# Expert rows carry their destination as an integer, and the scatter of results reads it from the loaded row tile

## The chip, the cores and the metric

One NeuronCore of a Trainium2 chip runs the whole program. The metric is device time in microseconds of one execution. Five engines run their own instruction streams and meet at semaphores: TensorE (PE), VectorE (DVE), ScalarE (ACT), GpSimd (POOL) and SyncE (SP), which here only issues transfers.

## The reference

The layer is an attention block and a mixture of experts, each with a residual and a layer norm. The input is 16 sequences of 512 tokens of width 128.

```
x = layernorm(x + attention(x))                      # 16 heads of width 8, latent width 64, causal
logits = x @ w_gate                                  # 8 experts
top_logits, sel = top_k(logits, 2); probs = softmax(top_logits)
h = silu(x @ w1[e]) * (x @ w3[e])                    # 128 -> 256, for each expert e
y = h @ w2[e]                                        # 256 -> 128
x = layernorm(x + sum over the token's 2 experts of probs * y)
```

Only the two chosen experts of a token matter, so the kernel sorts tokens by expert, works on tiles of 128 rows of one expert, and puts each result row back where its token's share is expected.

## The kernel before

The program has two stages. Until about 751 us it works through the 16 sequences: attention, the first layer norm, and the routing. For each sequence VectorE writes into `image` a row of 130 numbers for each token and choice: 128 values that GpSimd copies in, the share (column `E`) and the destination (column `E + 1`, line 1199), a row number of the DRAM tensor `expert_results`. It is stored as an fp32 number. GpSimd scatters these rows into `expert_rows` in DRAM, sorted by expert (line 663). Rows that fill a tile up come from `padding`, whose destination `NOWHERE` lies past the end, so that the scatter drops them.

The second stage, 144 jobs (`JOBS`; the first 104 are of sequences 0 to 11), does one tile of 128 rows each. Every engine's order is written out by hand, by the job number n:

- SP, `load_rows(n)`: waits, reads the tile's first row from the plan in SBUF (`value_load`, line 464), and issues the transfer of 128 rows into buffer n mod 8 of `rows` (line 465). The wait (line 463) is for the scaling of job n - 8 on ScalarE, the last reader of that buffer before the change. SP's queue is in order; in it stand also the stores of padding (line 459, ahead of the loads of jobs 70 to 77), the loads of results (line 471) and the stores of the output (line 476).
- TensorE, `job(n)`, in this order: transpose the rows of job n + 2 (line 918, into `attn`, after which ScalarE copies them to SBUF, line 1048), the first product of job n (line 924), the transposes of the hidden values of job n - 1 (line 935), the second product of job n - 2 (line 942). So the transpose for job n + 4 stands directly before the work that ends in job n's second product.
- ScalarE: silu of job n (line 1052), and for job n - 2 the result times its share, which is read from `rows` (line 1058, into `res`). Before it writes `res` it waits for the scatter of the job eight earlier.
- VectorE: for job n first the cast of the destinations to integers, `res_to<-rows` (line 1380), after a wait for the scatter of job n - 8, which still reads `res_to`; then the product of gate and hidden (line 1383), then the copy for job n - 1 (line 1387).
- GpSimd: waits for the scaling and for the cast, and scatters 128 result rows into `expert_results` (line 689). The scatters of `expert_rows` for the last two sequences stand among them, one ahead of each of the jobs 35 to 42 and 50 to 57.

From job 115 on the final sums and norms of the first 12 sequences stand among the jobs, a sequence every 2.4 jobs. After the last job come those of the last four.

In the names of the trace `q_stack` and `k_stack` are also `res`, the gate and the hidden values, which lie in the memory of the finished attention; `maxs` and `score` are the PSUM tiles of the products.

Of the kernel before, what the change touches and what calls it, by code (L numbers as in the profile page):

```python
# [6 lines left out]
INT32 = mybir.dt.int32  # L7
UINT32 = mybir.dt.uint32
# [4 lines left out]
P = 128  # L13
# [29 lines left out]
def wait(eng, sem, value):  # L43

    if not isinstance(value, int) or value > 0:
        eng.wait_ge(sem, value)


def wait_apart(eng, sem, value, passed):


    if not isinstance(value, int):
        eng.wait_ge(sem, value)
        eng.sem_inc(passed, 1)
    elif value > 0:
        eng.wait_ge(sem, value)
# [10 lines left out]
def build(nc, hidden, Wq, Wk_down, Wv_down, q_to_latent, v_up, Wout, w_gate, w1, w3, w2, out):  # L67
    B, T, E = hidden.shape
# [24 lines left out]
    NOWHERE = float(4 * TOKENS)  # L93
    FC = F // P
    XR, YR, TR, AHEAD = 8, 8, 4, 2
# [3 lines left out]
    y_dram = nc.dram_tensor("expert_results", (TOP * TOKENS, E), FP32, kind="Internal").ap()  # L99
# [13 lines left out]
    with ctx:  # L113
        def sb(name, shape, dt=FP32):
            return ctx.enter_context(nc.sbuf_tensor(name, shape, dt))
# [4 lines left out]
        def sem(name):  # L120
            return ctx.enter_context(nc.semaphore(name))

        def sems(name, n):
            return [sem(f"{name}{i}") for i in range(n)]
# [47 lines left out]
        image = sb("image", [P, TT, TOP, ROW])  # L172
# [8 lines left out]
        dest = sb("dest", [P, TT, TOP])  # L181
# [27 lines left out]
        padding = sb("padding", [P, ROW])  # L209
# [3 lines left out]
        rows = sb("rows", [P, XR, ROW])  # L213
# [3 lines left out]
        hid = job_room[:, 2 * T:3 * T].rearrange("p (v f) -> p v f", v=2)  # L217
        hidT = job_room[:, 3 * T:4 * T].rearrange("p (v c t) -> p v c t", v=2, c=FC)
        res = q_stack[2][:].rearrange("p g t -> p (g t)").bitcast(FP32)[:, 0:YR * E].rearrange("p (n e) -> p n e", n=YR)
        res_to = sb("res_to", [P, YR], UINT32)  # L220
        stats2 = sb("stats2", [P, TT, 6])
        mean_var2 = sb("mean_var2", [P, B, TT, 2])
        log_var2 = sb("log_var2", [P, B, TT])
# [23 lines left out]
        s_passed_pool, s_passed_dve, s_passed_pe = sem("pool_passed"), sem("dve_passed"), sem("pe_passed")  # L247
        s_w = sem("weights_loaded")
        s_const = sem("constants_made")
# [53 lines left out]
        s_ro = sem("row_step")  # L303
# [13 lines left out]
        s_h = sem("hidden_ready")  # L317
# [2 lines left out]
        s_jht = sem("hidden_transposed")  # L320
        s_hc = sem("hiddenT_copied")
        s_y = sem("result_ready")
        s_to = sem("destination_made")
        s_yc = sem("result_scaled")
        s_scat = sems("result_scattered", YR)
        s_l = sems("results_loaded", NB)
# [31 lines left out]
        def job_rounds(n):  # L358
            return 16 * (n // XR + 1)
# [7 lines left out]
        def final_at(n, start):  # L367

            return [b for b in range(HIDDEN) if FIRST_B + start + int(PACE * b) == n]
# [25 lines left out]
        def ones_in_stack(eng, i):  # L395

            eng.memset(k_stack[i][:].rearrange("p g t -> p (g t)").bitcast(FP32), BF16_ONES).then_inc(s_zero[i], 1)
# [4 lines left out]
        def _(sp):  # L402
# [57 lines left out]

            def load_rows(n):

                wait(sp, s_yc, n - XR + 1)
                row = sp.value_load(job_row[0:1, n:n + 1], min_val=0, max_val=SPARE)
                sp.dma_start(rows[:, n % XR, :], xs_dram[bass.ds(row, P), :]).then_inc(s_x[n % XR], 16)

# [11 lines left out]
            def step(b):  # L478
# [12 lines left out]
                if not b.exists and prev.exists:  # L491
                    sp.wait_ge(s_pl, PLAN)
                    sp.wait_ge(s_sct, TT * TOP * 16 * CHUNKS[0][1])
                    sp.wait_ge(s_pad, 16 * (X + 1))
                    for n in range(XR):
                        load_rows(n)
# [68 lines left out]
        def _(pool):  # L565
# [29 lines left out]
            pool.memset(ones_x[:], 1.0).then_inc(s_const, 1)  # L595
            pool.memset(padding[:], 0.0).then_inc(s_const, 1)
            pool.wait_ge(s_const, 13)
            pool.memset(padding[:, E + 1:E + 2], NOWHERE).then_inc(s_const, 1)
            ones_in_stack(pool, 0)

            def step(b):
# [41 lines left out]
            def normalize_heads(b):  # L643

                wait_apart(pool, s_rl[b.buf], 16 * (b.round + 1), s_passed_pool)
                wait_apart(pool, s_num[b.buf], 16 * (b.round + 1), s_passed_pool)
                wait_apart(pool, s_op, b.num, s_passed_pool)
                pool.tensor_tensor(headsT[:], numer[:], rden_all[:], ALU.mult).then_inc(s_ht, 1)

            def double_image(b):  # L650

                pool.wait_ge(s_x1, b.num + 1)
                wait(pool, s_sct, TT * TOP * 16 * b.num)
                pool.tensor_copy(image[:, :, 0, 0:E], x1[:, b.num])
                pool.tensor_copy(image[:, :, 1, 0:E], x1[:, b.num]).then_inc(s_im, 1)

            def scatter(b, n):

                if n == 0:
                    wait_apart(pool, s_rows, b.num + 1, s_passed_pool)  # L660
                    wait_apart(pool, s_im, b.num + 1, s_passed_pool)
                i, j = n // TOP, n % TOP
                pool.indirect_dma_start(  # L663
                    out=xs_dram, out_offset=bass.IndirectOffsetOnAxis(ap=row_i[:, i, j:j + 1], axis=0),
                    in_=image[:, i, j, :], in_offset=None).then_inc(s_sct, 16)

            def add_results(b):

                pool.wait_ge(s_l[b % NB], TOP * 16 * (b // NB + 1))
                wait(pool, s_a2, b - RB + 1)  # L670
                pool.tensor_tensor(yy[:, b % RB], ya[:, b % NB, 0], ya[:, b % NB, 1], ALU.add).then_inc(s_a1, 1)
# [3 lines left out]
            for n in range(JOBS):  # L675
                if n == 2:
                    double_image(NEAR)
                if n == 12:
                    normalize_heads(LAST)
                if 35 <= n < 35 + TT * TOP:  # L680
                    scatter(NEAR, n - 35)
                if n == 46:
                    double_image(LAST)
                if 50 <= n < 50 + TT * TOP:
                    scatter(LAST, n - 50)
                u = n % YR
                wait_apart(pool, s_yc, n + 1, s_passed_pool)
                wait_apart(pool, s_to, n + 1, s_passed_pool)
                pool.indirect_dma_start(out=y_dram, out_offset=bass.IndirectOffsetOnAxis(ap=res_to[:, u:u + 1], axis=0),  # L689
                                        in_=res[:, u, :], in_offset=None, bounds_check=TOP * TOKENS - 1,  # L690
                                        oob_is_err=False).then_inc(s_scat[u], 16)
                for b in final_at(n, 5):
                    add_results(b)
# [412 lines left out]
        def _(dve):  # L1106
# [82 lines left out]
            def place_shares(b):  # L1189

                n = PLACE * b.num
                dve.wait_ge(s_odds, b.num + 1)
                dve.tensor_scalar_add(odds1[:], odds[:, b.num % 2], 1.0).then_inc(s_ro, 1)
                dve.wait_ge(s_ro, n + 4)
                wait(dve, s_sct, TT * TOP * 16 * b.num)
                dve.reciprocal(image[:, :, 0, E], odds1[:]).then_inc(s_ro, 1)
                dve.wait_ge(s_ro, n + 5)
                dve.tensor_tensor(image[:, :, 1, E], odds[:, b.num % 2], image[:, :, 0, E], ALU.mult).then_inc(s_ro, 1)
                dve.tensor_copy(image[:, :, :, E + 1], dest[:]).then_inc(s_ro, 1)
                dve.wait_ge(s_ro, n + 7)  # L1200
                dve.tensor_scalar_add(dest[:], dest[:], float(T)).then_inc(s_ro, 1)
                dve.wait_ge(s_ro, n + 8)
                dve.tensor_copy(row_i[:], row_f[:]).then_inc(s_rows, 1)
# [108 lines left out]
            def step(b):  # L1312
                prev, nxt, far, done = b.plus(-1), b.plus(1), b.plus(2), b.plus(-2)
                for g in quads_of(b):
                    mb, mg = (b.plus(1), g + 1) if g + 1 < QUADS else (b.plus(2), 0)
                    ob, og = (b, g - 2) if g >= 2 else (b.plus(-1), g + QUADS - 2)
                    for m in range(MB):
# [14 lines left out]
                        if (g, m) == (2, 1) and done.exists:  # L1332
                            rank(done)
                            place_rows(done)
                            place_shares(done)
# [36 lines left out]
            def job(n):  # L1372

                v, back = n % 2, n - 1
                if n < JOBS:
                    w = n % YR
                    if n >= YR:
                        dve.wait_ge(s_scat[w], job_rounds(n) - 16)
                    dve.wait_ge(s_h, n + 1)
                    dve.tensor_copy(res_to[:, w:w + 1], rows[:, w, E + 1:E + 2]).then_inc(s_to, 1)  # L1380
                    dve.wait_ge(s_g, n + 1)
                    wait(dve, s_jht, n - 1)
                    dve.tensor_tensor(hid[:, v, :], gate[:, v, :], psH[:, v, F:2 * F], ALU.mult).then_inc(s_m, 1)  # L1383
                if back >= 0:
                    dve.wait_ge(s_jht, back + 1)
                    wait(dve, s_y, back - 1)
                    dve.tensor_copy(hidT[:, 1 - v].rearrange("p c t -> p (c t)"), psT[:, 1 - v, 0:F]).then_inc(s_hc, 1)
# [71 lines left out]
            for n in range(JOBS + 1):  # L1459
# [27 lines left out]
                if n == 33:  # L1487
                    place_shares(NEAR)
# [4 lines left out]
                if n == 48:  # L1493
                    place_shares(LAST)
# [43 lines left out]
```

## Time and profile before

| | |
|---|---|
| median of 3 runs | 1047.74 us (1045.08 to 1054.46) |
| the profiled execution, its own time | 1051.4 us |
| its span | 1049.7 us |
| granted TensorE clock, mean | 0.915 |
| first stage, to about | 751 us |
| transposes of the 144 jobs | 751.3 to 1017.0 us |
| after the last job's transpose | 33 us |

The page gives busy time per engine, busy share by slice, and the chain of work that ended last. The rows further down add views of the trace: windows (busy time of each engine in a stretch, with the number of instructions in brackets), timelines (start, length, engine, line, and in square brackets how long the engine sat idle before and for whom), waits, and pieces of the chain (start, length, what).

### The profile page before, as it was taken

Reading aid. Unit: us, or ns where it says so; the run is one execution under the profiler, and the core shown is the slowest. Engines: PE = TensorE matmul, PEld = TensorE weight load, DVE = VectorE, ACT = ScalarE, POOL = GpSimd, SP = SyncE. Lnnn points to the kernel's source line nnn. Section 1 sums busy time; section 2 is a strip of 40 time slices with the busy share of each in tenths; the row PEclk is TensorE's granted clock in tenths of the full one; section 3 lists DMA queues with packets and bytes.
Section 4 is the critical chain, followed back from the end, with each engine's and each line's share of the span. In section 5 each row is a group of like instructions: output and inputs, shape, how many; then the busy total and the mean of one; then the engine's idle time right before and its main releaser. Section 6 shows DMA issues by size and latency. Waiting matters only on the chain.

```text
span 1049.7 us, 23501 instructions
## 1 busy us (share of the span) xinstructions
PE 878.2 (84%) x7527; PEld 447.9 (43%) x7527; DVE 732.5 (70%) x1827; ACT 600.6 (57%) x1357; POOL 547.1 (52%) x714
## 2 busy tenths in 40 slices
PE   3568879888888798888888888889899999999980
PEld 1223334334344344443433434332366655666550
DVE  2578668878787988788877888755257555555993
ACT  1117656656576676565665756556345544555576
POOL 3104324654555646545455455564355577657763
PEclk9959989989899999898988999977599999999995
DMA  4445368365464563554636636121322223325665
GB/s 112 108 73 140 114 137 236 119 141 144 110 149 135 132 155 126 137 134 123 135 123 136 155 100 149 57 65 46 101 79 74 71 86 98 88 79 138 174 178 171
DMA packets 123446, 126.71 MB, mean 121 GB/s; under 512 B 22940, under 2 KB 103330, under 8 KB 120256
## 3 DMA queue, kind: packets, MB, share of 16 engines
q1 hardware_dynamic: 114624, 108.28, 40.3%
q0 software_dynamic: 8704, 16.93, 4.8%
q8 instruction: 65, 1.06, 0.5%
q14 instruction: 53, 0.43, 0.1%
HBM read 59.66 MB, written 65.75 MB: 119 GB/s over the span
## 4 chain that ended last, share of the span: by engine, by line
PE 52%; DVE 16%; POOL 8%; DMA 7%; issue 7%; ACT 7%; SPq 2%; ACTq 0%; DVEq 0%; POOLq 0%
PE attn L801 11%; DVE part_max L1210 9%; PE maxs L924 9%; PE maxs L749 6%; PE score L942 5%; PE score L724 4%; PE misc L866 4%; DMA k_stack<-parts_k 4%; ACT probs L998 4%; POOL expert_rows L663 3%; POOL probs L620 2%; PE maxs L935 2%; PE misc L844 2%; PE misc L819 1%; PE misc L870 1%
## 5 line engine op out<-in xcount | busy, mean ns | idle before, releaser
L998 ACT ACTIVATE probs<-score 128x512 f32<-128x512 f32 x640 | 364.2, 599 | 254.3 <-PE score L724 250.8
L1210 DVE TENSOR_REDUCE part_max<-maxs 128x8 f32<-128x1024 f32 x320 | 385.9, 1219 | 142.1 <-PE maxs L776 139.3
L620 POOL TENSOR_SCALAR_AFFINE_SELECT probs<-probs 128x512 f32<-128x512 f32 (+1 forms) x320 | 175.3, 548 | 321.0 <-ACT probs L998 319.6
L749 PE MATMUL maxs<-k_stack,q_stack 48*128 48x512 bf16 (+3 forms) x1024 | 220.5, 321 | 61.6 <-DVE part_max L1210 42.6
L724 PE MATMUL score<-q_stack,k_stack 51*128 51x512 bf16 (+3 forms) x1024 | 254.4, 318 | 17.7 <-ACT probs L998 11.3
L801 PE MATMUL attn<-probs,v_aug 128*32 128x512 f32 (+3 forms) x2048 | 220.0, 506 | 3.9 <-DVE heads_out L1322 2.3
L689 POOL DMA_INDIRECT expert_results<-q_stack,res_to x144 | 141.5, 982 | 99.3 <-ACT q_stack L1058 46.2
L749 PEld LDWEIGHTS maxs<-k_stack,q_stack 48*128 48x128 bf16 x1024 | 74.6, 97 | 230.2 <-issue 117.9
L774 PE MATMUL maxs<-ahead,rows_of 64*128 64x256 bf16 (+1 forms) x640 | 157.9, 267 | 0.0
L924 PE MATMUL maxs<-w,k_stack 128*128 x288 | 151.3, 607 | 0.8 <-ACT k_stack L1048 0.6
L663 POOL DMA_INDIRECT expert_rows<-image,row_i x128 | 126.6, 989 | 26.3 <-issue 25.0
L776 PE MATMUL maxs<-ahead,rows_of 64*128 64x128 bf16 (+1 forms) x640 | 130.5, 215 | 0.0
L724 PEld LDWEIGHTS score<-q_stack,k_stack 51*128 51x128 bf16 x1024 | 71.5, 95 | 69.5 <-ACT probs L998 55.4
L1052 ACT ACTIVATE k_stack<-maxs 128x256 f32<-128x256 f32 x144 | 55.0, 382 | 62.9 <-PE maxs L924 62.6
L942 PE MATMUL score<-w2s,k_stack 128*128 x576 | 90.3, 280 | 0.0
L1058 ACT ACTIVATE q_stack<-score,rows 128x128 f32<-128x128 f32 x144 | 52.9, 367 | 54.4 <-PE score L942 51.9
L935 PEld LDWEIGHTS maxs<-ident,k_stack 128*128 128x128 f32 x288 | 39.5, 141 | 89.4 <-DVE k_stack L1383 50.1
L942 PEld LDWEIGHTS score<-w2s,k_stack 128*128 128x128 f32 x576 | 76.1, 193 | 3.5 <-issue 3.2
L1383 DVE TENSOR_TENSOR k_stack<-k_stack,maxs 128x256 f32<-128x256 f32 x144 | 60.6, 421 | 24.0 <-ACT k_stack L1052 22.8
L776 PEld LDWEIGHTS maxs<-ahead,rows_of 64*128 64x128 bf16 x640 | 62.7, 103 | 25.9 <-issue 7.8
L1380 DVE CAST res_to<-rows 128x1 uint32<-128x1 f32 x144 | 21.6, 150 | 71.9 <-PE maxs L924 63.8
L801 PEld LDWEIGHTS attn<-probs,v_aug 128*32 128x32 f32 x2048 | 43.1, 113 | 48.7 <-issue 38.1
(163 smaller groups left out, 1068.0 us busy)
## 6 DMA issues: line engine op xcount, KB each, us to landing
heads<-heads_out SPq DMA_DIRECT2D x64, 256.0 KB
q_stack<-parts_q SPq DMA_DIRECT2D x32, 384.0 KB, 6.1
k_stack<-parts_k SPq DMA_DIRECT2D x32, 384.0 KB, 8.9
rows<-expert_rows SPq DMA_DIRECT2D x144, 65.0 KB
probs<-expert_results SPq DMA_DIRECT2D x32, 256.0 KB, 3.4
parts_q<-q_parts SPq DMA_DIRECT2D x16, 384.0 KB, 2.5
parts_k<-k_parts SPq DMA_DIRECT2D x16, 384.0 KB, 2.5
x<-_attn_hidden_states_dram SPq DMA_DIRECT2D x16, 256.0 KB, 3.1
```

Source lines behind the costliest of these rows:

```text
L620: pool.affine_select(out=blocks, in_=blocks, compare_op=ALU.is_ge, fill=0.0, base=0, pattern=pattern, channel_multiplier=-1).then_inc(s_tr ...
L663: pool.indirect_dma_start(out=xs_dram, out_offset=bass.IndirectOffsetOnAxis(ap=row_i[:, i, j:j + 1], axis=0), in_=image[:, i, j, :], in_of ...
L689: pool.indirect_dma_start(out=y_dram, out_offset=bass.IndirectOffsetOnAxis(ap=res_to[:, u:u + 1], axis=0), in_=res[:, u, :], in_offset=Non ...
L724: return pe.matmul(bank[:, c0:c0 + T - P * j], ks[lo:lo + R, HP * g + pr, P * j:P * j + P], qs[lo:lo + R, HP * g + pr, P * j:T], start=sta ...
L749: pe.matmul(bank[:, c0:c0 + P * (i + 1)], qs[lo:lo + MAX_ROW, HP * g + pr, P * i:P * i + P], ks[lo:lo + MAX_ROW, HP * g + pr, 0:P * (i + 1 ...
L774: pe.matmul(cols, rows_of[lo:lo + HALF, 0], ahead[lo:lo + HALF, 0:n], start=False, stop=True, skip_group_check=True)
L776: last = pe.matmul(cols[:, :, HALF:P], rows_of[lo:lo + HALF, 1], ahead[lo:lo + HALF, 0:n, 0:HALF], start=False, stop=True, skip_group_chec ...
L801: last = pe.matmul(attn[CT * q:CT * (q + 1), P * j:T], v_aug[:, b.buf, v0:v0 + CT], src, start=j == 0, stop=j == TT - 1)
L924: pe.matmul(psH[:, v, :], rowsT[:, n % TR, :], w13[:, bass.ds(expert[n], 1), :].rearrange("p o f -> p (o f)"), start=True, stop=True).then ...
L942: last = pe.matmul(psY[:, v, 0:E], hidT[:, v, c, :], w2_rows[:, :, c, :].rearrange("p o e -> p (o e)"), start=c == 0, stop=c == FC - 1)
L998: act.activation(probs[:, g % 2, k, :], score[:, k % 2], ACT.Exp).then_inc(s_exp, 1)
L1210: dve.tensor_reduce(part_max[:, kind, :, at:at + 4], maxs[:, (g * MB + m) % 2].rearrange("p c (i t) -> p c i t", t=P), AX.X, ALU.max)\
```

## The change

The destination is stored as an int32 in `image` and in `padding`, in the same column. The cast among the jobs, its tile `res_to` and its semaphore go. The scatter of results takes its row numbers from the loaded tile, `rows[:, u, E + 1]`, read as uint32. A buffer of `rows` is therefore read until the scatter of its job has landed, so `load_rows(n)` now waits for the scatter of job n - 8.

```diff
-        res_to = sb("res_to", [P, YR], UINT32)
+        rows_to = rows[:, :, E + 1:E + 2].bitcast(UINT32)
...
             def load_rows(n):
 
-                wait(sp, s_yc, n - XR + 1)
+                if n >= XR:
+                    sp.wait_ge(s_scat[n % YR], job_rounds(n) - 16)
                 row = sp.value_load(job_row[0:1, n:n + 1], min_val=0, max_val=SPARE)
...
-            pool.memset(padding[:, E + 1:E + 2], NOWHERE).then_inc(s_const, 1)
+            pool.memset(padding[:, E + 1:E + 2].bitcast(INT32), NOWHERE).then_inc(s_const, 1)
...
                 wait_apart(pool, s_yc, n + 1, s_passed_pool)
-                wait_apart(pool, s_to, n + 1, s_passed_pool)
-                pool.indirect_dma_start(out=y_dram, out_offset=bass.IndirectOffsetOnAxis(ap=res_to[:, u:u + 1], axis=0),
+                pool.indirect_dma_start(out=y_dram, out_offset=bass.IndirectOffsetOnAxis(ap=rows_to[:, u], axis=0),
...
-                dve.tensor_copy(image[:, :, :, E + 1], dest[:]).then_inc(s_ro, 1)
+                dve.tensor_copy(image[:, :, :, E + 1].bitcast(INT32), dest[:]).then_inc(s_ro, 1)
...
                 if n < JOBS:
-                    w = n % YR
-                    if n >= YR:
-                        dve.wait_ge(s_scat[w], job_rounds(n) - 16)
-                    dve.wait_ge(s_h, n + 1)
-                    dve.tensor_copy(res_to[:, w:w + 1], rows[:, w, E + 1:E + 2]).then_inc(s_to, 1)
                     dve.wait_ge(s_g, n + 1)
```

On SP's queue no instruction moves; what changes is the semaphore that the load of the plan's entry waits for. Before, from the load of job 8 on:

```order
L464 TENSOR_LOAD job_row [waits result_scaled]
L464 ISA x2
L465 ISA
L465 DMA rows<-expert_rows 128x130
L464 TENSOR_LOAD job_row [waits result_scaled]
```

And now:

```order
L464 TENSOR_LOAD job_row [waits result_scattered0]
L464 ISA x2
L465 ISA
L465 DMA rows<-expert_rows 128x130
L464 TENSOR_LOAD job_row [waits result_scattered1]
```

The semaphores `result_scattered0` to `7` rise when the scatter of a job has landed. Everything behind this load on SP's queue waits with it.

On VectorE one instruction of three goes from each job. Before, at jobs 11 and 12:

```order
L1380 CAST res_to<-rows 128x1 [waits hidden_ready,result_scattered3]
L1383 TENSOR_TENSOR k_stack<-k_stack,maxs 128x256 [waits hidden_transposed,gate_made]
L1387 COPY k_stack<-maxs 128x256 [waits result_ready,hidden_transposed]
L1380 CAST res_to<-rows 128x1 [waits hidden_ready,result_scattered4]
L1383 TENSOR_TENSOR k_stack<-k_stack,maxs 128x256 [waits hidden_transposed,gate_made]
```

And now (the lines are those of the changed kernel):

```order
L1377 TENSOR_TENSOR k_stack<-k_stack,maxs 128x256 [waits hidden_transposed,gate_made]
L1381 COPY k_stack<-maxs 128x256 [waits result_ready,hidden_transposed]
L1377 TENSOR_TENSOR k_stack<-k_stack,maxs 128x256 [waits hidden_transposed,gate_made]
```

VectorE no longer waits for a scatter there; GpSimd's scatters keep their places and wait for the scaling alone.

## Rows read from the trace of the kernel before

**Rows 1.** The page: shares of the chain by engine.

```profile
PE 52%; DVE 16%; POOL 8%; DMA 7%; issue 7%; ACT 7%; SPq 2%; ACTq 0%; DVEq 0%; POOLq 0%
```

**Rows 2.** Windows: stretch, length, busy PE PEld DVE ACT POOL, clock, DMA share, GB/s.

```profile
901.00:926.00 25.00, 25.00 (x139) 16.98 (x139) 14.00 (x46) 13.75 (x46) 14.81 (x16) 1.00 0.28 80
...
976.00:1001.00 25.00, 22.95 (x114) 14.14 (x114) 23.65 (x100) 14.62 (x47) 19.55 (x19) 1.00 0.58 167
1001.00:1026.00 25.00, 20.13 (x100) 12.24 (x98) 20.48 (x89) 17.69 (x52) 16.47 (x16) 1.00 0.55 158
...
1017.00:1050.00 33.00, 6.78 (x37) 4.36 (x35) 14.77 (x70) 23.67 (x63) 11.74 (x11) 0.66 0.55 159
```

**Rows 3.** Windows of line 918 alone, one transpose a job; PE busy (x), PEld (x), clock.

```profile
751.00:801.00 50.00, 8.15 (x27) 4.14 (x27) 0.93 0.27 78
801.00:951.00 150.00, 23.11 (x83) 12.05 (x83) 0.99 0.29 82
951.00:1017.00 66.00, 9.26 (x34) 4.83 (x34) 1.00 0.62 178
```

**Rows 4.** Timeline, two jobs of the quiet stretch.

```profile
924.15 0.27 PE L918 MATMUL attn<-ident,rows 128*128 128x128 f32 x1
...
925.39 0.15 DVE L1380 CAST res_to<-rows 128x1 uint32<-128x1 f32 x1 [0.53 <-PE maxs L924]
...
925.74 0.42 DVE L1383 TENSOR_TENSOR k_stack<-k_stack,maxs 128x256 f32<-128x256 f32 x1 [0.19 <-ACT k_stack L1052]
925.79 0.27 PE L918 MATMUL attn<-ident,rows 128*128 128x128 f32 x1
```

**Rows 5.** Pieces of the chain: a scaling, SP's load after it, a load to its landing.

```profile
887.72 0.38 ACT q_stack L1058
...
888.82 0.34 SPq L465
...
895.66 1.89 DMA rows<-expert_rows
```

**Rows 6.** Timeline, from the transpose of job 77 to the scatter of job 73.

```profile
897.59 0.33 PE L918 MATMUL attn<-ident,rows 128*128 128x128 f32 x1
...
899.61 0.37 ACT L1058 ACTIVATE q_stack<-score,rows 128x128 f32<-128x128 f32 x1 [0.28 <-PE score L942]
...
900.75 0.97 POOL L689 DMA_INDIRECT expert_results<-q_stack,res_to  x1 [1.15 <-ACT q_stack L1058]
```

**Rows 7.** Pieces of the chain: scatters, from GpSimd's start to the landing.

```profile
847.05 3.04 DMA expert_rows<-image,row_i
...
878.75 2.32 DMA expert_results<-q_stack,res_to
...
953.29 2.21 DMA expert_results<-q_stack,res_to
```

**Rows 8.** Pieces of the chain: a load in the last stretch.

```profile
978.29 4.16 DMA rows<-expert_rows
```

**Rows 9.** Timelines of the first jobs: the scatter and the transpose that meet, and a later transpose.

```profile
767.18 1.00 POOL L689 DMA_INDIRECT expert_results<-q_stack,res_to  x1 [4.21 <-ACT q_stack L1058]
768.00 0.27 PE L918 MATMUL attn<-ident,rows 128*128 128x128 f32 x1
799.79 0.27 PE L918 MATMUL attn<-ident,rows 128*128 128x128 f32 x1
```

**Rows 10.** Timeline of GpSimd where row scatters stand among the jobs.

```profile
830.46 0.98 POOL L689 DMA_INDIRECT expert_results<-q_stack,res_to  x1 [0.30 <-ACT q_stack L1058]
...
833.01 0.98 POOL L689 DMA_INDIRECT expert_results<-q_stack,res_to  x1 [0.30 <-DVE res_to L1380]
```

**Rows 11.** Timeline of ScalarE around its table loads.

```profile
814.74 1.28 ACT L1088 ACT_TABLE_LOAD   x1
...
817.64 0.28 ACT L1048 ACTIVATE k_stack<-attn 128x128 f32<-128x128 f32 x1
```

**Rows 12.** View of line 689: lengths of GpSimd's scatters, least, median and most (ns).

```profile
L689 POOL DMA_INDIRECT expert_results<-q_stack,res_to x144: 964/971/1262, 762.0 to 1026.4; - x144
```

More of the change, by code:

```diff
@@ L322, in build @@
         s_y = sem("result_ready")
-        s_to = sem("destination_made")
         s_yc = sem("result_scaled")
```

## The prediction

> **What bounds the kernel now.** I read the page's chain first, then windows over the jobs, then single jobs, then what each transfer takes. Over the whole program TensorE holds half of the chain [rows 1]; the change leaves the first stage alone but for two small writes that now make integers (the memset of `padding`, the store in `image`; same size, no cost), so only the 144 jobs matter. In their quiet stretch TensorE is busy for all of 25.00 us, at the full clock of 2.4 GHz, while VectorE is at 14 us and GpSimd at 15 [rows 2]. Two transposes of neighbouring jobs start at 924.15 and 925.79 [rows 4]: a job costs 1.64 us there, and TensorE is the bound. Elsewhere it is slower: 83 jobs in 150 us (1.81 each), then 34 in 66 us (1.94), where VectorE is at 23.65 of 25 us because the final sums stand among the jobs [rows 2, 3].
>
> **The cast that goes.** It takes 0.15 us and ends before the gate is there; the product behind it starts when ScalarE delivers [rows 4]. In the quiet stretch its removal buys nothing: the cover is the wait for the gate, and under that TensorE. Only in the last stretch can it count, 34 x 0.15 = 5.1 us at most, if VectorE stays the bound there. The wait for the scatter ahead of it goes too, but ScalarE has the same wait ahead of its result, so that order stays.
>
> **GpSimd.** One wait fewer per scatter; the scatter starts after the scaling in any case. The shortest of 144 scatters took 964 ns and the median 971 [rows 12]: if all of the excess came from VectorE's casts, 144 x 0.007 = 1.0 us would be won, beside other work. I take zero. The Trainium skill (SBUF — State Buffer, Two separate sides) has a rule by which it would be more: VectorE copies from SBUF to SBUF can lock GpSimd out of the port pair with which it writes descriptors. By that rule some scatters would come down from several us; the trace does not agree, with a median 7 ns above the least. Where the scatter reads its row numbers (a stride of 130 numbers, not 8) no row shows by itself; between nothing and the 0.3 us by which the longest scatter exceeds the median [rows 12], I take zero, since a number per partition is read either way.
>
> **The wait that is added.** This is the term that decides. A load into a buffer had to wait for the scaling of the job eight earlier; now it waits until that job's scatter has landed. That closes a loop through the buffers of `rows`. Start at the transpose of job n + 4. TensorE then does the rest of that step, whose last product is that of job n; ScalarE scales it, GpSimd starts its scatter: 900.75 - 897.59 = 3.16 us, in a step that had just waited for a load [rows 6]. The scatter lands 2.32 us after GpSimd's start [rows 7]. SP then reads the plan and issues: from the scaling's end at 887.72 + 0.38 = 888.10 to 888.82 is 0.72 us [rows 5]. The load of job n + 8 lands 1.89 us later, and its transpose starts at 897.59, 0.04 us after 895.66 + 1.89 [rows 5, 6]. Sum: 3.16 + 2.32 + 0.72 + 1.89 + 0.04 = **8.13 us from the transpose of job n + 4 to that of job n + 8**, so four jobs take at least 8.13 us, 2.03 each. TensorE's own work for four is 4 x 1.64 = 6.56 us [rows 4]. Before, the loop left SP at the scaling, not at the landing: 8.13 less 2.32 and less some 0.77 to GpSimd's start (900.75 - 899.61 - 0.37, rows 6) is 5.04 us, under 6.56, and the loads were hidden. Now the loop is longer by 1.6 us than what hid it. A queue that is short of time by latency, not by work, does not catch up, so each group of four jobs pays it.
>
> Three stretches, by rows 3:
>
> - 751 to 801 us, 27 jobs. GpSimd's second scatter started only at 767.18, and by the new wait the transpose of job 9 can't start before 767.18 + 2.32 + 0.72 + 1.89 + 0.04 = 772.15; it started at 768.00. From there 17 jobs at 2.03 give 806.7 for job 26, which stood at 799.79 [rows 9]: **+6.9 us**.
> - 801 to 951 us, 83 jobs at 2.03: 168.5 us. On top of it: for 16 jobs GpSimd does a row scatter too, 833.01 - 830.46 = 2.55 us a pair [rows 10], 16 x 0.52 = 8.3 us, since nothing is buffered any more against GpSimd's delay; the table loads hold ScalarE for 817.64 - 814.74 = 2.9 us [rows 11], of which a job's idle time (2.03 less 13.75 us / 15.2 jobs = 0.90, rows 2) takes 1.1, leaving 1.8; and where SP stores padding its own step was (895.66 - 888.82) / 3 = 2.28 us [rows 5], for 8 jobs 2.0 us. Together 180.6 against 150: **+30.6 us**.
> - 951 to 1017 us, 34 jobs. Transfers are slower under twice the traffic (167 GB/s against 80, rows 2); a load took 4.16 us [rows 8], others about as before. Lower bound 2.03, upper (8.13 + 4.16 - 1.89) / 4 = 2.60 us a job; I take the middle, 2.30, as both kinds of load were seen: 78.2 against 66, **+12.2 us**. VectorE's 23.65 of 25 us then spread over longer steps, so it stops being late, and the casts' 5.1 us are worth nothing.
>
> After the jobs nothing changes. Sum: 6.9 + 30.6 + 12.2 = 49.7, against the profiled execution's own 1051.4: 1101.1. That execution was 3.7 us above the median of 1047.74, so I forecast **1097 us**. Behind SP's new wait stand also the loads of results and the stores of output; I cost them at nothing, since SP needs 0.72 + 0.34 us a job for the load [rows 5] and idles for the rest of 2.03, and without that idle time they would each delay a load by their issue.
>
> **The rivals.**
>
> *Slower transfers* (0.08). If a scatter takes the middle of 2.32 and 3.04 and a load the middle of 1.89 and 4.16 [rows 5, 7, 8], the loop is 8.13 + 0.36 + 1.13 = 9.62, 2.41 a job: +14.8, then 83 x 2.41 + 2.2 + 1.4 - 150 = +53.6, and with 2.60 in the last stretch +22.4: 90.8 in all, **1139 us**. Against it: most loads and scatters in the quiet stretch landed at the short times, and fewer jobs per us make less traffic. The Trainium skill (DMA: Bandwidth & Descriptors, Anatomy of one DMA) speaks for part of it: about 2.0 us fixed for every transfer. Taken so, with 0.15 us for 65 KB, an estimate by that page is 2.30 us a job and some 1119 us; the trace's load is 1.89 with everything in it, and goes first.
>
> *The clock falls* (0.04). TensorE now idles a fifth of the time, and in the idle last 33 us the granted clock was 0.66 [rows 2]. At 1.2 GHz its 2.02 us in the loop (899.61 - 897.59, rows 6) double: 10.15 / 4 = 2.54 a job, with the terms above +17.6, +62.5 and +29.5: **1157 us**. Against it: at 20.13 busy of 25 us, the same share, the clock was 1.00 [rows 2].
>
> *Not slower* (0.05). The loads stay hidden, and VectorE, the bound of the last stretch, gains its casts: 1047.7 - 5.1 = **1043 us**. It needs scatter and load together under 6.56 - 3.16 - 0.72 - 0.04 = 2.64 us, where the shortest seen are 2.21 + 1.89 = 4.10 [rows 5, 7]. That is the point from which it decides, and it is far. That the change does not do what it says is in here: the order of SP's queue shows the new wait on every load from job 8 on.
>
> **How the numbers follow.** Forecast 0.83, the rivals 0.08, 0.04 and 0.05. Low end of the sum: the first delay alone in the first stretch (4.2), a scatter of 2.21 and nothing on top (83 x 2.005 - 150 = 16.4), 2.2 in the last: 1071. High end: scatters of 2.68 and all loads of the last stretch at 4.16: 8.4 + 35.9 + 22.4, 1114. The range is 1074 to 1122: a little of the low end is cut, since row scatters and padding have to go somewhere, and it reaches towards the first rival. About 1% is what a measurement of this kernel can tell; only the rival "not slower" lies inside, 0.04 of its 0.05, and 0.01 is left for faster.
>
> **What would show it.** In the changed kernel's profile SP's line 464 waits for the scatter, not for ScalarE; TensorE's transpose waits for the load in most jobs, about 0.4 us each; its busy share in 901 to 926 falls from 25.00 to about 20 us, with 12 transposes where 15 stood; a job takes 2.03 us there, and the loop's five pieces can be read as above. VectorE loses 144 casts and idles more. Wrong would be: transposes that still start back to back, a job of 1.64 us, or a loop of 8.1 us with more or fewer than four jobs in it.

## The result and the profile after

| | before | after |
|---|---|---|
| median of the runs shown with the result (6 each) | 1048.07 us | 1117.55 us |
| ratio, 95% interval | | 1.0755 (1.0685 to 1.0825) |
| profiled execution, its own time | 1051.4 us | 1116.56 us |
| its span | 1049.7 us | 1114.8 us |

The change makes the kernel slower. A ratio leaves out the runs that fell in the slow state (over 1.5% above the fastest of their kernel), one of 2539.59 us after the change among them; after_rows9 has one run left and so no ratio, and the profiles of wait_only, rows8_moved, after_rows9, after_rows12_b, tuned12 and tuned12_casts are of such runs. The ratio is higher than the quotient of the medians (1.066): times 1048.07 it says 1127 us. The forecast was 1097 us, with a range to 1122: the median is 20.6 us above the forecast and inside the range, the ratio's 1127 above the range. A second group of runs of the changed kernel gave 1.0686 (1.0591 to 1.0781).

The start of the jobs moves by some microseconds between executions (738 to 766 us in the profiles of this study), so the time of the jobs, from the first transpose to the last, is the sharper measure. Two profiles of one kernel differ in it by 4.1 us (the two below) and by 0.9 us (with twelve row buffers, further down). In the view of TensorE's transpose line the times stand behind the durations. After, then the changed kernel profiled again:

```profile
L917 PE MATMUL attn<-ident,rows x144: 272/327/476, 748.3 to 1082.1; 128*128 128x128 f32 x144
```

```profile
L917 PE MATMUL attn<-ident,rows x144: 272/328/477, 753.5 to 1083.2; 128*128 128x128 f32 x144
```

The jobs take 333.8 and 329.7 us, and took 265.6 (751.4 to 1017.0). From the last transpose to the end of the span it is 32.7 us in both kernels, and 33.5 us in the changed kernel's second profile.

The windows answer [rows 2, 3]; columns as there. All engines first, then line 917 alone:

```profile
901.00:926.00 25.00, 20.26 (x99) 12.63 (x98) 9.61 (x29) 10.58 (x34) 10.38 (x12) 1.00 0.29 79
801.00:951.00 150.00, 122.08 (x614) 77.70 (x612) 57.63 (x187) 67.26 (x201) 80.72 (x85) 1.00 0.24 69
```

```profile
751.00:801.00 50.00, 6.54 (x21) 3.27 (x21) 0.91 0.20 56
801.00:951.00 150.00, 19.68 (x65) 9.02 (x64) 1.00 0.24 69
```

TensorE, busy for all of 25.00 us in the same window before, is at 20.26; in the 150 us 65 jobs pass instead of 83. No engine is busy throughout, which is what a latency bound looks like. Who waits now (waits over the jobs: engine and line, for whom, us, times, longest), SP's queue first:

```profile
SPq L464 <- DMA expert_results<-q_stack,rows: 146.3, 103, 8.8
```

Before:

```profile
SPq L464 <- ACT q_stack L1058: 81.5, 105, 6.7
```

TensorE and VectorE after, then TensorE before:

```profile
PE attn L917 <- DMA rows<-expert_rows: 57.8, 59, 3.3
DVE k_stack L1377 <- ACT k_stack L1051: 177.4, 128, 5.6
```

```profile
PE attn L918 <- DMA rows<-expert_rows: 3.0, 6, 1.0
```

SP's loads waited 81.5 us for the scaling before, and now wait 146.3 us for scatters. TensorE waits for loads 57.8 us in 59 times, against 3.0 us in 6 times before. The chain of 801 to 951 us is one of transfers; after, then before:

```profile
by line: DMA expert_results<-q_stack,rows 27.1%; DMA rows<-expert_rows 22.0%; issue 12.3%; PE maxs L923 10.8%; SPq L464 5.4%; PE score L941 5.0%; ACT q_stack L1057 3.8%; PE attn L917 3.5%; PE maxs L934 2.3%; POOL expert_results L688 1.7%; P
```

```profile
by line: PE maxs L924 38.8%; PE score L942 20.6%; PE maxs L935 10.2%; issue 5.3%; PE attn L918 5.3%; DMA expert_results<-q_stack,res_to 4.6%; POOL expert_results L689 2.6%; DMA expert_rows<-image,row_i 2.0%; DMA rows<-expert_rows 1.3%; SPq 
```

Before, scatters of results and loads held 5.9% of that stretch (4.6 and 1.3), now 49.1%. One turn of the loop, in the chain's own pieces (start, us, what), with transfers of ordinary length:

```profile
996.75 0.33 PE attn L917
...
998.77 0.38 ACT q_stack L1057
...
999.91 2.27 DMA expert_results<-q_stack,rows
...
1002.20 0.27 SPq L464
...
1002.91 1.73 DMA rows<-expert_rows
...
1004.68 0.33 PE attn L917
```

That is the transpose of job 109, the scaling and scatter of job 105, the load and the transpose of job 113: 7.93 us for four jobs, where 8.13 was worked out. And one of the bad turns, by the timelines of TensorE, ScalarE and GpSimd:

```profile
881.23 0.33 PE L917 MATMUL attn<-ident,rows 128*128 128x128 f32 x1 [0.96 <-DMA rows<-expert_rows]
```

```profile
883.28 0.37 ACT L1057 ACTIVATE q_stack<-score,rows 128x128 f32<-128x128 f32 x1 [0.31 <-PE score L941]
```

```profile
885.16 0.96 POOL L663 DMA_INDIRECT expert_rows<-image,row_i  x1 [0.30 <-issue]
886.43 0.98 POOL L688 DMA_INDIRECT expert_results<-q_stack,rows  x1 [0.30 <-ACT q_stack L1057]
```

Its end, in the chain's pieces:

```profile
886.43 4.69 DMA expert_results<-q_stack,rows
...
891.85 1.78 DMA rows<-expert_rows
...
893.67 0.33 PE attn L917
```

That is the transpose of job 58, the scaling and scatter of job 54, the load and the transpose of job 62. The turn takes 12.44 us, for two reasons. GpSimd was still at the row scatters of the last sequences: it started the scatter 2.78 us after the end of the scaling, where the good turn has 0.77. And the scatter landed 4.69 us after that start, where the good turn has 2.27. The chain puts a later scaling (885.99, job 55's) ahead of this scatter, since that one ended just before it; counting the instructions in order gives the jobs.

### The profile page after: what moved, and what is told of

Same layout as the page of the kernel before. It is cut to its first block, busy times and chain, and to the rows that moved or that the text cites. A ratio compares the mean times of both kernels' runs of the same rounds, so it can differ in the third digit from the quotient of the medians.

```text
span 1114.8 us, 23077 instructions
## 1 busy us (share of the span) xinstructions
PE 897.0 (80%) x7527; PEld 457.3 (41%) x7527; DVE 714.4 (64%) x1683; ACT 607.7 (55%) x1357; POOL 546.6 (49%) x714
## 4 chain that ended last, share of the span: by engine, by line
PE 39%; DMA 18%; DVE 11%; POOL 10%; issue 10%; ACT 7%; SPq 3%; POOLq 0%; ACTq 0%; DVEq 0%
PE attn L800 10%; DMA expert_results<-q_stack,rows 7%; DVE part_max L1209 7%; PE maxs L748 6%; DMA rows<-expert_rows 6%; POOL expert_rows L663 4%; PE score L723 4%; PE maxs L923 4%; PE misc L865 4%; DMA k_stack<-parts_k 4%; ACT probs L997 4%; POOL probs L620 3%; PE score L941 2%; PE misc L843 2%; SPq L464 1%
## 5 line engine op out<-in xcount | busy, mean ns | idle before, releaser
L800 PE MATMUL attn<-probs,v_aug 128*32 128x512 f32 (+3 forms) x2048 | 216.9, 499 | 4.2 <-DVE heads_out L1321 2.5
L688 POOL DMA_INDIRECT expert_results<-q_stack,rows x144 | 140.8, 978 | 160.9 <-ACT q_stack L1057 122.2
L923 PE MATMUL maxs<-w,k_stack 128*128 x288 | 160.9, 641 | 1.0 <-ACT k_stack L1047 1.0
L917 PE MATMUL attn<-ident,rows 128*128 128x128 f32 x144 | 44.5, 309 | 60.4 <-DMA rows<-expert_rows 57.8
L1047 ACT ACTIVATE k_stack<-attn 128x128 f32<-128x128 f32 x144 | 39.3, 273 | 59.2 <-PE attn L917 58.7
```

What stands on the lines that cost most here:

```text
L800: last = pe.matmul(attn[CT * q:CT * (q + 1), P * j:T], v_aug[:, b.buf, v0:v0 + CT], src, start=j == 0, stop=j == TT - 1)
L923: pe.matmul(psH[:, v, :], rowsT[:, n % TR, :], w13[:, bass.ds(expert[n], 1), :].rearrange("p o f -> p (o f)"), start=True, stop=True).then ...
```

## The experiments

"Jobs" is the time from the first transpose to the last in the profiled execution. Ratios are to the kernel before, on the same chip.

| kernel | row buffers, jobs per turn | jobs, us | median, us | ratio, interval |
|---|---|---|---|---|
| before | 8, not in the loop | 265.6 | 1048.07 | |
| ints_only | 8, not in the loop | 265.1 | 1055.32 | 1.0035 (0.9996 to 1.0074) |
| after | 8, 4 | 333.8 | 1117.55 | 1.0755 (1.0685 to 1.0825) |
| after_again | 8, 4 | 329.7 | 1115.48 | 1.0686 (1.0591 to 1.0781) |
| wait_only | 8, 4 | 331.5 | 1119.82 | 1.0555 (1.0479 to 1.0632) |
| rows8_moved | 8, 4 | 334.1 | 1123.05 | 1.0691 (1.0626 to 1.0757) |
| early_read | 8, 4 | 316.2 | 1105.79 | 1.0508 (1.0441 to 1.0575) |
| early_read_b | 8, 4 | 319.1 | 1111.19 | 1.0623 (1.0499 to 1.0746) |
| after_rows9 | 9, 5 | 292.7 | 1079.43 | not given |
| after_rows10 | 10, 6 | 274.7 | 1064.80 | 1.0205 (1.0115 to 1.0296) |
| after_rows12 | 12, 8 | 273.9 | 1061.08 | 1.0077 (1.0040 to 1.0115) |
| after_rows12_b | 12, 8 | 274.8 | 1057.57 | 1.0067 (1.0027 to 1.0106) |
| tuned12 | 12, 8 | 267.1 | 1050.30 | 0.9963 (0.9916 to 1.0011) |
| tuned12_casts | 12, not in the loop | 261.7 | 1050.90 | 0.9987 (0.9954 to 1.0021) |

**wait_only.** The wait of the change in the kernel before, and nothing else:

```diff
-                wait(sp, s_yc, n - XR + 1)
+                if n >= XR:
+                    sp.wait_ge(s_scat[n % YR], job_rounds(n) - 16)
```

> The kernel before, with one thing of the change: a load of rows waits for the scatter of the job eight earlier instead of its scaling. Casts, fp32 destinations and res_to stay. Theory A (the loop through the eight row buffers: transpose, product, scaling, scatter landed, load, transpose, four jobs per turn): all of the loss is here, 1117 us, between 1112 and 1124. Rival B (the scatter that reads its row numbers from the row tile, or integer rows, cost the time; the wait is hidden): 1048 us.

Jobs 331.5 us, between the changed kernel's 333.8 and 329.7, with all 144 casts there:

```profile
L919 PE MATMUL attn<-ident,rows x144: 272/328/474, 759.0 to 1090.5; 128*128 128x128 f32 x144
```

The loss is the wait's. Reading the row numbers out of the row tile has no share that shows, and neither have the casts, while the loop binds. The ratio, 1.0555, is lower than the changed kernel's, and the intervals do not meet that of the first group (1.0685 to 1.0825). It comes from another group of runs; its median, 1119.82, is the higher of the two, and the jobs do not bear a difference out. What makes the ratios differ is not known.

**ints_only.** The integers of the change alone. The cast is now a copy between uint32, and the scatter still reads `res_to`:

```diff
-            pool.memset(padding[:, E + 1:E + 2], NOWHERE).then_inc(s_const, 1)
+            pool.memset(padding[:, E + 1:E + 2].bitcast(INT32), NOWHERE).then_inc(s_const, 1)
...
-                dve.tensor_copy(image[:, :, :, E + 1], dest[:]).then_inc(s_ro, 1)
+                dve.tensor_copy(image[:, :, :, E + 1].bitcast(INT32), dest[:]).then_inc(s_ro, 1)
...
-                    dve.tensor_copy(res_to[:, w:w + 1], rows[:, w, E + 1:E + 2]).then_inc(s_to, 1)
+                    dve.tensor_copy(res_to[:, w:w + 1], rows[:, w, E + 1:E + 2].bitcast(UINT32)).then_inc(s_to, 1)
```

> The kernel before, with destinations kept as integers from image and padding on, VectorE copying them (uint32 to uint32) into res_to; the load of rows waits for the scaling, as before. Theory A: 1048 us, within 4. Rival B, as far as integer rows are meant: towards 1117 us.

1.0035, an interval that holds 1, and jobs of 265.1 us: integers cost nothing that shows. The median of 1055.32 lies above the 1044 to 1052 that was expected. The kernel before, run beside it, was at 1051.05, 3 us above its own earlier median; the 4 us left are no more than the interval allows.

**early_read.** The load of the plan's entry leaves the loop, the wait stays:

```diff
+                row = sp.value_load(job_row[0:1, n:n + 1], min_val=0, max_val=SPARE)
                 if n >= XR:
                     sp.wait_ge(s_scat[n % YR], job_rounds(n) - 16)
-                row = sp.value_load(job_row[0:1, n:n + 1], min_val=0, max_val=SPARE)
```

> The changed kernel, with SP reading the plan's entry ahead of the wait for the scatter instead of behind it, so of the 0.72 us from the landing to the load's issue some 0.6 leaves the loop. Theory A: the loop turns 29 to 34 times over the jobs, 0.6 us less each, 17 to 20 us: 1098 us, between 1095 and 1103. If the jobs were limited by work of an engine and not by this loop: 1117 us.

> As early_read, beside the changed kernel: theory A 17 to 20 us under after_again (0.6 us off each of some 30 turns); if the first result was a difference of chips, the same as after_again.

The piece did go. In the chain of early_read a scatter lands at 965.66 and the load starts 0.17 us later, where it was 0.72:

```profile
962.79 2.87 DMA expert_results<-q_stack,rows
...
965.83 1.76 DMA rows<-expert_rows
967.59 0.04 issue
967.63 0.33 PE attn L917
```

The jobs are 316.2 and 319.1 us against 333.8 and 329.7, 14 us less in the mean, where 17 to 20 were expected: 134 jobs are 33 turns, 33 x 0.55 = 18. A term of the loop is worth about its length times the turns; the missing 4 us are less than the two pairs spread, and their cause was not separated. The whole runs show less. The first median, 1105.79, lies above the 1095 to 1103 that was written down. The second, 1111.19, is 4.3 us under that of the changed kernel beside it, where 17 to 20 were expected, and the intervals of those two ratios overlap (1.0499 to 1.0746, and 1.0591 to 1.0781). So the gain rests on the jobs.

**after_again**, the changed kernel in the group of the next runs.

> The changed kernel itself, so that the others of this group stand beside it on one chip. 1117 us, ratio to before 1.06 to 1.08.

1.0686, as expected.

**Nine, ten and twelve row buffers.** The results keep eight. The row tile moves into memory of `v_aug`, a tile of the attention, so the first loads also wait until the attention has read it; `rows8_moved`, with eight buffers in the new place, is the control of that.

```diff
-    XR, YR, TR, AHEAD = 8, 8, 4, 2
+    XR, YR, TR, AHEAD = 12, 8, 4, 2
...
-        rows = sb("rows", [P, XR, ROW])
+        v_flat = v_aug[:].rearrange("p v n -> p (v n)")
+        rows = v_flat[:, v_flat.shape[1] // STACK:][:, 0:XR * ROW].rearrange("p (n r) -> p n r", n=XR)
...
-                    sp.wait_ge(s_scat[n % YR], job_rounds(n) - 16)
+                    sp.wait_ge(s_scat[(n - XR) % YR], job_rounds(n - XR))
```

> The changed kernel with 12 row buffers, which lie in memory that the attention has left (v_aug); results keep eight. Theory A: a turn of the loop now spans eight jobs, so 8.1 us, or 9 with late transfers, stands against 8 x 1.64 = 13.1 us of TensorE's work, and the loads are hidden again: 1043 to 1050 us, 1047 the likeliest, since the casts' 5 us lie on the path in the last stretch alone. Rival B: 1117 us.

> The changed kernel with nine row buffers: a turn of the loop spans five jobs, 8.13 us at the short transfer times against 5 x 1.64 = 8.2 us of TensorE's work. If what the sum lacked is lateness that can't be made good (each transfer that is late in a turn with no slack moves every later job; theory J), some 27 turns lose 0.5 to 0.8 us each: 1061 to 1071 us. If the loop simply takes its mean or short time (theory M): 1048 to 1052 us.

> The changed kernel with ten row buffers: a turn spans six jobs, 9.8 us of TensorE's work against 8.13, a slack of 1.7 us. Theory J: only transfers late by more than that count, 1048 to 1056 us. Theory M: 1048 us.

> Control: the changed kernel with its eight row buffers in the memory that after_rows9 to after_rows12 use (v_aug). If the place of the buffers matters not: as the changed kernel, jobs 328 to 335 us from the first transpose to the last, about 1116 us. If the place itself gave the time back: well under 1100.

TensorE's waits for loads over the jobs, with nine buffers, with ten, with twelve:

```profile
PE attn L922 <- DMA v_aug<-expert_rows: 27.4, 29, 4.0
```

```profile
PE attn L922 <- DMA v_aug<-expert_rows: 14.0, 20, 2.0
```

```profile
PE attn L922 <- DMA v_aug<-expert_rows: 3.7, 5, 1.6
```

The place is without effect (334.1 us of jobs, as after). The number is everything: 57.8 us of waiting with eight buffers, 27.4 with nine, 14.0 with ten, 3.7 with twelve. This is the loop.

With nine buffers a turn spans five jobs, 8.2 us of TensorE's work. The turn at short transfer times, 8.13, fits in, and yet the jobs are 18.8 us longer than with twelve. So theory M at the short times is refuted. It does not follow that single late transfers do all of it (theory J). Over all 144 jobs of after_rows9 a scatter took 2.60 us in the mean and a load 2.08, by the landings in the trace. With these the turn is 3.16 + 2.60 + 0.72 + 2.08 + 0.04 = 8.60 us, and 27 turns that are 0.40 us too long make 11 of the 18.8 us, an estimate. The rest can be transfers that are later than the mean, or GpSimd and SP being late; the run does not tell these apart.

With ten buffers and 1.7 us of slack per turn the jobs take 274.7 us, as with twelve, but in part because twelve buffers lose more at the start: to the transpose of job 26 it is 50.2 us with ten and 53.0 with twelve, from there on 224.6 and 220.9. So some 4 us of the loop are left with ten.

The medians of nine and ten were higher than expected (1079.43 for 1061 to 1071, 1064.80 for 1048 to 1056), for twelve too (1061.08 for 1043 to 1050), in part because even where the loop no longer bound, the jobs were 8 us longer than before. That was a miss of its own, and the next runs take it up.

**tuned12 and tuned12_casts.** In the trace of after_rows12 SP, which now passes each load only when a scatter has landed, stores and reloads the reciprocals of the last sequence late, and is the bound while it stores padding between its loads:

```profile
888.80 0.34 SPq L469 DMA_DIRECT2D v_aug<-expert_rows  x1
889.90 0.35 SPq L462 DMA_DIRECT2D expert_rows<-padding  x1
891.02 0.34 SPq L469 DMA_DIRECT2D v_aug<-expert_rows  x1
```

A step is 2.22 us, over a job's 1.64. tuned12 and tuned12_casts both have twelve buffers and three edits on SP's queue; tuned12_casts keeps the casts and the wait for the scaling. The edits, beside the early read:

```diff
-                if n == XR + 8:
+                if n == XR + 5:
                     store_recip(LAST)
...
-                if XR + 62 <= n < XR + 62 + X:
-                    store_padding(1, n - XR - 62)
+                if XR + 62 <= n < XR + 62 + 2 * X and (n - XR) % 2 == 0:
+                    store_padding(1, (n - XR - 62) // 2)
```

> after_rows12 with three edits on SP's queue: the plan's entry read ahead of the wait; the store and reload of the last sequence's reciprocals three loads earlier; the stores of padding one in every second job instead of one in each. With the new wait the reciprocals came 4 us later than before, and SP's step with padding, 2.2 us, was over a job's 1.64 for eight jobs. Removing both should give back 6 to 8 us of the 8 by which the jobs of after_rows12 are longer than those of the kernel before (273.9 against 265.6 us from the first transpose to the last): jobs 265 to 268 us, total 1040 to 1050 us, ratio to before 0.99 to 1.00.

> The kernel before, casts and fp32 destinations and the wait for the scaling kept, with 12 row buffers and the same three edits. If the casts cost what the prediction allowed, 5 us in the last stretch at most, tuned12 is 0 to 5 us under this one; if other waits of VectorE there take their place, both are the same within 2 us. Jobs 262 to 267 us.

> after_rows12 again, beside tuned12 on one chip: jobs about 274 us from the first transpose to the last, ratio to before 1.00 to 1.01.

tuned12's jobs take 267.1 us, 7 to 8 less than after_rows12 (273.9, 274.8). Of the 6.8 us to the first, 4.3 lie ahead of job 26 (53.0 and 48.7 us), where the reciprocals stand, and 1.5 between jobs 72 and 80 (17.6 and 16.1), near the padding. What each of the three edits gave was not measured apart.

```profile
L922 PE MATMUL attn<-ident,v_aug x144: 272/273/446, 751.6 to 1018.7; 128*128 128x128 f32 x144
```

```profile
L923 PE MATMUL attn<-ident,v_aug x144: 272/273/445, 761.0 to 1022.7; 128*128 128x128 f32 x144
```

The second row is tuned12_casts: 261.7 us with the 144 casts, 5.4 less than without them. Up to the transpose of job 72 the two are level (135.4 and 135.3 us from the first transpose). 3.0 us arise between jobs 72 and 80, where SP stores padding and where one of them waits for a scatter and the other for a scaling, and 2.2 from job 109 on. So no gain from leaving out the casts shows where VectorE is busiest. But the two kernels differ in the wait too, so this pair does not measure the casts alone. In whole runs neither version differs from the kernel before, since both intervals hold 1. No version here beats it.

## Why the prediction came out as it did

What it named right: the added wait decides, through a loop of the eight buffers with four jobs to a turn; wait_only and the series of buffer numbers show it. Right as well were the worth of the cast while the loop binds (none: wait_only has the casts, the changed kernel has not), the place of the waits (SP's line 464 for the scatter, TensorE's transpose for the load), TensorE's 20.26 busy us where "about 20" stood, and that nothing changes after the last job. Near it was the pace in the 25 us: 11 transposes start there, for 12. Not right were the waits one by one: TensorE waits for a load in 59 of 144 jobs, 0.98 us each, where "in most jobs, about 0.4 us each" stood; 0.4 us is the mean over all jobs.

The step that failed is the size of the turn, "8.13 us from the transpose of job n + 4 to that of job n + 8", and with it the three stretches. By the transposes of the timelines, counted from the first:

| stretch | before | after | after_again | measured | predicted |
|---|---|---|---|---|---|
| to job 26 | 48.4 | 59.1 | 58.1 | +10.7, +9.7 | +6.9 |
| job 26 to 109 | 150.5 | 189.4 | 190.0 | +38.9, +39.5 | +30.6 |
| job 109 to 143 | 66.7 | 85.3 | 81.6 | +18.6, +14.9 | +12.2 |
| all | 265.6 | 333.8 | 329.7 | +68.2, +64.1 | +49.7 |

All three are too small; measured is 1.2 to 1.6 times predicted. The profiled span grew by 65.1 and not by 68.2, as the jobs started 3.1 us earlier.

Where it sits: in 801 to 951 us the shares of the chain give scatters 0.271 x 150 = 40.7 us and loads 0.220 x 150 = 33.0 us. The 65 jobs are 16.3 turns, so 2.50 and 2.03 us a turn, and a turn takes 150 / 16.3 = 9.2 us. The sum had 2.32 and 1.89 for the transfers. That is low for the transfers, since the chain does not run through one in every turn. Followed back by starts and landings in the trace, from the transpose of job 143 to that of job 9, the 134 jobs of the changed kernel are 28 turns through a transfer and 22 single steps in TensorE's own order. The mean of the 28 turns, piece by piece (us):

| piece of the turn | in the sum | after | after_again |
|---|---|---|---|
| transpose to the end of the scaling | 2.39 | 2.44 | 2.43 |
| to GpSimd's start | 0.77 | 1.21 | 1.11 |
| scatter to its landing | 2.32 | 2.82 | 2.75 |
| to the load's issue | 0.72 | 0.75 | 0.76 |
| load to its landing | 1.89 | 1.99 | 2.13 |
| to the transpose | 0.04 | 0.04 | 0.04 |
| sum | 8.13 | 9.25 | 9.22 |

The mis-sized terms are the scatter, 0.50 us too short, and GpSimd's start, 0.44 us too early; the load adds 0.10. That makes 28 x 1.12 = 31 us. The 22 steps took 2.43 us each, 0.40 over the 2.03, 9 us more. Of these 40 us the prediction had laid 21 on top (8.3, 1.8, 2.0, and 9.2 in the last stretch); the other 19 are what it lacks.

Why a row of ordinary length was the wrong one to take: the transfers have a long tail. In the kernel before, the 144 scatters took 2.30 us in the median and 2.61 in the mean, the loads 1.84 and 2.03; after, 2.27 and 2.56, and 1.82 and 1.99. A loop with no slack pays the mean at least, and the trace of the kernel before already had it. It can pay more, since the four jobs of a turn are bound to each other by TensorE's order: a late transfer moves all that follows, and no later short one makes it good. On the turns above the scatter is 2.82 us, between the mean of all, 2.56, and the mean of the latest of each four, 3.10; the load is at the mean of all. So the latest of four is too much for a term.

How much each part gives is an estimate, from these times. Let each transpose start at the later of two: the one before it plus 1.64 us, or the one four jobs earlier plus 3.92 us (3.16 + 0.72 + 0.04), a scatter and a load. From job 8 to job 143 this gives 274 us with 2.32 and 1.89 throughout, 286 with the means, and 294 with each transfer's own time. It gives 308 with each scatter's late start on GpSimd added, and 313 with SP's late issues. The profile has 318. So of the 44 us over the first figure the tail of the transfers and its coupling are 20, GpSimd 14 and SP 5, and 5 stay open. This is worked out from the trace and not shown by an experiment; no run changes GpSimd's other work.

The terms laid on top were not measured one by one. On the 28 turns GpSimd is late by 28 x 0.44 = 12 us. 6.2 of it is in four turns where a row scatter stands right ahead of the result's, the prediction's term of 8.3. Another 6.0 is in five turns that end behind job 100; in four of them the final sums on GpSimd (line 671) stand right ahead of the scatter, which the prediction did not count. Two such places in the chain:

```profile
1008.92 1.26 POOL q_stack L671
1010.34 4.34 DMA expert_results<-q_stack,rows
...
1026.53 1.28 POOL q_stack L671
1027.97 3.38 DMA expert_results<-q_stack,rows
```

They show the last stretch, too. The prediction costed it by a slow load (4.16 us). In the four turns that end at jobs 118, 125, 130 and 134 the loads took 1.79 to 2.31 us, and it was the scatters that were slow, 3.38 to 4.34 us.

The rivals. "Slower transfers" at 1139 was on the right track as to cause, too far as to size. What the prediction held against it did not help: traffic in 801 to 951 us fell from 82 to 69 GB/s, and the mean scatter there went from 2.41 to 2.49 us, the mean load from 1.91 to 1.93. "The clock falls" came true for single steps only. "Not slower" is refuted by every run with the new wait and eight buffers.

The expectation that an idle SP hides what stands in its queue was wrong in kind for more buffers: once the loads were off the path, the reciprocals and the padding behind SP's waits cost, with the early read, 7 to 8 us (after_rows12 against tuned12). In the changed kernel itself that share was not measured apart; the estimate above gives 5 us for all of SP's late issues.

## What to carry to other kernels

Before a copy is removed that moves a few bytes out of a buffer, ask what the copy sets free: here 0.15 us of VectorE beside other work released a row buffer some 3 us earlier (0.77 us to GpSimd's start and 2.3 us to the landing), and that time was on the path. Write down the loop that each buffer ring closes, count the jobs in a turn (buffers less the jobs already in flight between load and release), and compare the turn's latency with that many jobs of the busiest engine. Where slack is near zero, take the mean of the transfers in the trace for the term and not a usual one, and add what each engine in the loop is late by when it has other work. With 1.7 us of slack a turn some 4 us of the loss in the jobs were left here.

## What the runs showed of the hardware

Over the 144 scatters of 128 rows in the changed kernel the landing came 2.27 us after GpSimd's start in the median, 2.56 in the mean and 5.82 at the most. What makes one late was not tested. Traffic goes with it in the kernel before: at 82 GB/s (801 to 951 us) the median was 2.26 us, from 951 us on, at 158 to 178 GB/s, 3.01. But in the changed kernel one of 4.69 us came with the core at 70 GB/s. The Trainium skill (DMA: Bandwidth & Descriptors, Anatomy of one DMA) puts most of a transfer's fixed time into the receipt of the last write, which it says can be surprisingly long towards HBM; these runs can't show which part of the time it was.

TensorE's clock fell to its lower level, 1.2 GHz (0.5 of full speed in these columns), for single steps. The columns are those of [rows 2]:

```profile
951.00:954.50 3.50, 3.23 (x9) 2.08 (x10) 0.51 (x2) 0.66 (x2) 0.34 (x1) 0.53 0.24 64
957.00:975.00 18.00, 15.91 (x83) 10.32 (x82) 6.80 (x18) 8.50 (x28) 8.72 (x9) 1.00 0.22 61
```

Ahead of it TensorE had waited 2.08 us for a load:

```profile
951.27 0.48 PE L917 MATMUL attn<-ident,rows 128*128 128x128 f32 x1 [2.08 <-DMA rows<-expert_rows]
```

The next transpose started at 954.61, 3.3 us later instead of 1.64. A wait of that length did not always bring the fall: TensorE waited 2.41 us up to 893.67, and the clock of the next 3.5 us was 1.00.

```profile
893.67:897.17 3.50, 3.50 (x19) 2.38 (x20) 1.23 (x4) 1.58 (x5) 1.41 (x3) 1.00 0.27 76
```

Over 801 to 951 us the mean clock was still 1.00, so this is a small part of the loss.
